# Moving one block of input loads from behind head group 1 to behind head group 3

## What was changed

The block with the output weights, `x`, the biases and the first expert's weights (nine transfers) leaves the loop over head groups, where it stood behind the stack loads of group 1, and stands behind the loop, so that it is issued after the stack loads of group 3. Nothing else changes; no wait is added or taken away, and the step order is the same.

```diff
                     if b == 1:
                         for k in range(2):
                             load_stack(a, k)
-                    if (a, b) == (1, 1):
-
-                        for dst, name, s in ((w_o, "w_o", late_in), (rms_col, "rms_col", late_in),
-                                             (head_mean, "head_mean", late_in), (x_res, "x", late_in),
-                                             (gamma, "gamma", late_in), (b1_sb, "b1", b_in), (b2_sb, "b2", b_in)):
-                            sp.dma_start(dst[:], t[name]).then_inc(s, 16)
-                        for e in range(W_EARLY):
-                            sp.dma_start(w1_sb[e][:], t["w1"][e]).then_inc(w_in[e], 16)
-                            sp.dma_start(w2_sb[e][:], t["w2"][e]).then_inc(w_in[e], 16)
-
-
+
+
+                for dst, name, s in ((w_o, "w_o", late_in), (rms_col, "rms_col", late_in),
+                                     (head_mean, "head_mean", late_in), (x_res, "x", late_in),
+                                     (gamma, "gamma", late_in), (b1_sb, "b1", b_in), (b2_sb, "b2", b_in)):
+                    sp.dma_start(dst[:], t[name]).then_inc(s, 16)
+                for e in range(W_EARLY):
+                    sp.dma_start(w1_sb[e][:], t["w1"][e]).then_inc(w_in[e], 16)
+                    sp.dma_start(w2_sb[e][:], t["w2"][e]).then_inc(w_in[e], 16)
                 sp.wait_ge(scores_ready, NU * H)
```

## The computation

```python
A1, A2 = softmax(causal(Q1 @ K1.T * s)), softmax(causal(Q2 @ K2.T * s))     # per head
O = (A1 - lam * A2) @ V
O = O / sqrt(mean(O * O) + EPS) * rms_scale * (1 - LAMBDA_INIT)             # per head
x = layernorm(X + concat(O) @ Wo.T)
xn, sn = rmsnorm(x) * norm_gamma, rmsnorm(slot_embeds) * slot_norm_gamma
logits = einsum(xn, sn)                                                     # 512 x (8 experts * 128 slots)
slots = einsum(xn, softmax(logits, rows))
eo = gelu(slots @ w1 + b1) @ w2 + b2                                        # per expert
out = layernorm(x + softmax(logits, slots) @ eo)
```

## The kernel as it stood

| what | value |
|---|---|
| median time | 261.59 us |
| profiled execution, and its span | 260.48 us, 258.7 us |
| busy share of the span: TensorE, VectorE, ScalarE, GpSimd | 86%, 77%, 61%, 29% |
| busy in 80 to 100 us: TensorE, VectorE, ScalarE | 19.94, 19.85, 18.63 us of 20 |
| DMA in 50 to 60 us, in 80 to 100 us | 368 GB/s, 81 GB/s |
| issue to landing: `w_o`, `x`, `gamma` | 8.4, 8.5, 8.6 us |
| scaling of `w_o` on GpSimd (L873) | starts at 95.32, takes 1.17 us |
| next step of GpSimd, `inv_rms` (L877) | starts at 99.44 after 2.95 us idle |
| TensorE transposes (L532) at 104.21 us | after 0.82 us idle, released by GpSimd |

### One profiled run, no edit

One profiled execution on the slowest core, in us unless ns is written; L12 is line 12 of the kernel. 1 busy time (PEld: TensorE's weight loads), 2 busy tenths in 40 slices (PEclk: granted clock), 3 DMA queues, 4 the chain that ended last, 5 costly groups with the idle time before them and its releaser, 6 DMA issues.

```text
span 258.7 us, 4390 instructions; the slowest of 8 cores (256.3 to 258.7 us)
## 1 busy us (share of the span) xinstructions
PE 222.5 (86%) x1560; PEld 182.3 (70%) x1560; DVE 198.0 (77%) x410; ACT 157.9 (61%) x446; POOL 74.7 (29%) x97
## 2 busy tenths in 40 slices
PE   0696666999879999899999959998997999999990
PEld 0572343876657777787797727777897999899990
DVE  2061657687899999999863385894899999999955
ACT  1010467687889998898874044884666499795100
POOL 5009001011212446543824072000000039094004
PEclk9999796899999999999999986999999999999997
DMA  6978859995972830000079920000049498000002
GB/s 125 330 219 182 154 182 179 276 399 210 186 164 71 180 59 4 0 4 0 4 267 285 342 82 1 0 3 0 0 168 315 181 337 302 3 0 0 3 0 82
DMA packets 10966, 34.27 MB, mean 132 GB/s; under 512 B 1600, under 2 KB 2624, under 8 KB 8640
## 3 DMA queue, kind: packets, MB, share of 16 engines
q1 hardware_dynamic: 10080, 31.17, 41.6%
q10 hardware_dynamic: 864, 2.82, 3.8%
HBM read 29.26 MB, written 4.72 MB: 131 GB/s over the span
## 4 chain that ended last, share of the span: by engine, by line
DVE 37%; PE 37%; DMA 15%; ACT 5%; issue 4%; POOL 2%; SPq 0%; POOLq 0%; DVEq 0%; ACTq 0%
DMA qk_scr<-stage 9%; DVE neg_max L968 7%; PE psum L532 6%; DVE w_lo L1094 5%; PE psum L480 4%; PE psum L507 3%; DMA w_qk<-in_w_qk 3%; DVE h_hi L1086 3%; DVE max_run L1098 3%; DVE prob L989 3%; DMA k_stack<-qk_scr 3%; PE psum L553 3%; DVE h_lo L1087 3%; DVE logits L1117 2%; PE psum L588 2%
## 5 line engine op out<-in xcount | busy, mean ns | idle before, releaser
L747 ACT ACTIVATE prob<-psum,neg_max 128x512 f32<-128x512 f32 (+3 forms) x128 | 65.8, 538 | 9.9 <-DVE neg_max L968 9.4
L507 PE MATMUL psum<-k_stack,q_stack 128*128 128x512 f32 (+3 forms) x128 | 40.8, 387 | 8.3 <-ACT prob L747 7.0
L968 DVE TENSOR_REDUCE neg_max<-psum 128x1 f32<-128x384 f32 (+1 forms) x96 | 43.3, 498 | 5.9 <-PE psum L517 5.0
L532 PE MATMUL psum<-ident,prob 128*128 128x128 f32 x320 | 42.6, 274 | 0.8 <-POOL prob L847 0.8
L532 PEld LDWEIGHTS psum<-ident,prob 128*128 128x128 f32 x320 | 35.9, 142 | 1.8 <-issue 1.0
L507 PEld LDWEIGHTS psum<-k_stack,q_stack 128*128 128x128 f32 x128 | 21.9, 197 | 19.9 <-ACT prob L747 14.0
L847 POOL TENSOR_TENSOR prob<-prob,weight 128x128 f32<-128x128 f32 (+1 forms) x32 | 15.8, 514 | 67.1 <-DVE weight L983 66.8
L663 PE MATMUL psum<-slots_t,w 128*128 128x128 f32 x256 | 30.0, 275 | 0.9 <-ACT slots_t L791 0.9
L663 PEld LDWEIGHTS psum<-slots_t,w 128*128 128x128 f32 x256 | 29.3, 192 | 1.2 <-issue 1.1
L480 PE MATMUL psum<-x_t,w_qk 128*128 128x256 f32 x64 | 20.9, 456 | 8.5 <-DMA w_qk<-in_w_qk 8.5
L747 ACT ACTIVATION_READ_ACCUMULATOR prob<-psum,neg_max 128x1 f32 x128 | 27.6, 216 | 0.0
(11 more groups left out here) (139 smaller groups left out, 456.3 us busy)
## 6 DMA issues: line engine op xcount, KB each, us to landing
w<-in_w SPq DMA_DIRECT2D x16, 1024.0 KB, 9.4
qk_scr<-stage SPq DMA_DIRECT2D x16, 256.0 KB
q_stack<-qk_scr SPq DMA_DIRECT2D x8, 256.0 KB, 5.2
k_stack<-qk_scr SPq DMA_DIRECT2D x8, 256.0 KB, 6.2
slot_raw<-in_slot ACTq DMA_DIRECT2D x1, 1024.0 KB, 12.6
q_stack<-qk_scr SPq DMA_DIRECT2D x8, 128.0 KB, 5.3
k_stack<-qk_scr SPq DMA_DIRECT2D x8, 128.0 KB, 7.0
b_sb<-in_b SPq DMA_DIRECT2D x1, 1024.0 KB, 9.4
```

The costliest lines, as they stand in the source:

```text
L507: mm(s_bank(n)[:, col:col + KEYS[qt]], q_stack[hg % 2][:, branch, a % GH, P * qt:P * qt + P], k_stack[hg % 2][:, a % GH, 0:KEYS[qt]], star ...
L532: last = mm(t_bank(n)[:, col + P * (qt - j):col + P * (qt - j) + P], prob[a % P_SLOTS][:, branch, P_COL[qt] + P * j:P_COL[qt] + P * j + P] ...
L747: last = ac(prob[a % P_SLOTS][:, branch, P_COL[qt]:P_COL[qt] + KEYS[qt]], s_bank(n)[:, col:col + KEYS[qt]], ACT.Exp, scale=-1.0, bias=neg_ ...
L968: last = v.tensor_reduce(neg_max[:, a, branch, qt:qt + 1], s_bank(n)[:, col:col + KEYS[qt]], AX.X, ALU.min)
```

## Forecast, written ahead of the run

Attention was taken as bound by compute, with VectorE, ScalarE and TensorE nearly full. From 261.6 us, 1.1 us gained at the store wait and 0.5 us lost at MS gave 261.0 us, range 259.7 to 262.6 us.

## On the chip

The edit cost 0.56% of the run time.

The changed kernel takes 263.29 us (median of 8 runs), against 261.57 us for the kernel before, measured beside it: a ratio of 1.0056, 95% interval 1.0035 to 1.0076. It is slower by 0.56%, clear of the noise. The profiled execution took 263.04 us; its slowest core is core 1, with a span of 261.2 us. The lines of the changed kernel stand two lower in the file, so L563 is now the first reader of `head_mean` and L728 the write of a stage buffer.

A forecast was written before the change was run, and what follows sets the result against it.

The forecast's parts named there:

- ScalarE's wait for the store of a stage buffer: Before group 3's write of the first stage buffer, ScalarE idles 1.09 us; moving the loads should gain about 1.1 us.
- TensorE would wait 1.3 to 2.0 us at MS: At the head_mean matmuls, ready at 97.04 us, TensorE waits for gamma, landing at 98.3 to 99.0 us.
- GpSimd, which scales `w_o` only then, would end 0.1 to 0.7 us late: After the late loads, GpSimd scales w_o and ends 0.1 to 0.7 us behind the 99.44 us of its next step.
- Part of the wait is hidden, and 0.5 us are lost: Behind MS, TensorE's three-unit lead and 0.8 us idle at 104.2 us hide part of its wait; 0.5 us lost.
- the slack that was to hide the wait: TensorE's idle time for GpSimd at 104.2 us, put at 0.8 us, was to absorb part of the wait.
- The strongest way to the other side: TensorE's 2.0 us wait at MS is lost in full, 2.5 with slow landing, so the time becomes 263.0 us.

## Review

### Why the prediction was wrong

The main cause of the slower time: at the step MS, the product with `head_mean` for the first head group, TensorE now waits for the late loads, and on the cores that wait 1.2 us or more its clock falls to half for some 3 to 7 us behind the wait. With the loads left late and only this wait taken away, the kernel took 260.74 us, 0.9954 of before; with it, 263.29 us, 1.0056. The wait and what follows it thus cost 1.0056 / 0.9954, or 1.0%: 2.7 us (1.8 to 3.6 by the two intervals together).

- *VectorE, ScalarE and TensorE are nearly full, and ScalarE's wait for the store of a stage buffer is worth 1.1 us.* Right in mechanism and size. ScalarE's idle time behind the store is gone. With only the biases and expert weights moved, so that nothing waits at MS, the kernel took 260.78 us, 0.49% less than before, or 1.3 us (interval 0.7 to 1.9); with all nine loads late and the wait at MS taken away it is 1.2 us (0.5 to 1.9). By core, the idle time had been 0 to 1.3 us; the page showed the slowest core.
- *TensorE would wait 1.3 to 2.0 us at MS.* Nearly right. It waits 0.52 to 1.96 us, by core. The forecast was worked out from one core; the slowest of eight is what is timed, and it is one that waits long.
- *GpSimd, which scales `w_o` only then, would end 0.1 to 0.7 us late.* It did not matter: the next step of GpSimd needs the result of MS, and so was later still.
- *Part of the wait is hidden, and 0.5 us are lost.* This is the step that failed: it is 2.7 us. Two things were wrong in it. First, the sum had no term for the clock. From the start of MS, so without the wait, to the same step of the last head group, the four cores of the changed kernel with a full clock took 42.65 or 42.66 us, and the four on which it fell 43.78 to 45.43 us: 1.1 to 2.8 us more. That this is the clock and not the delay is shown by extra matmuls in front of MS. With 2.15 or 4.30 us of them in the changed kernel, MS is late on every core, the clock stays full, and the same stretch takes 42.56 to 42.59 us. In the kernel before, a delay of 2.16 us cost 3.9 us when TensorE was idle and 1.7 us when it had work.
  Second, the slack that was to hide the wait went with the change. It was the 0.82 us for which TensorE idled for GpSimd at 104.2 us. With the loads late and no wait at MS, this idle time is only 0.30 to 0.33 us, as VectorE is no longer slowed there (see the last section). VectorE, itself nearly full, then waits for MS almost as long as TensorE did: 1.87 us, against 1.96 us, on the slowest core. In the kernel before, where the slack is still there, about 1.0 us of the 2.15 us of extra work is made up by the last head group (42.58 us for the stretch, against 43.55 us).
- *The strongest way to the other side: the wait lost in full, 263.0 us.* The time was met within 0.3 us, but as the less likely case and by another sum, part delay and part clock: that it came so near is luck.

The clock was to be seen before. On the slowest core of the kernel before, TensorE waited six times between 34 and 43 us, up to 1.32 us each, with 2.06 us of work from 36 to 40 us; its granted clock is 0.61 from 40 to 44 us and 0.53 from 44 to 48 us. The Trainium skill, "TensorE: Matmul & The Clock Gate", Part 1: The HAM clock gate, puts it as "the default state is throttled, and activity releases the throttle". The traces here agree: at MS, waits of 1.19 us and more were followed by half the clock (1.2 of 2.4 GHz), while work in place of the wait kept the full one, and behind some microseconds of work it was full again, by 106 us on nearly all cores. The length of one wait does not settle it: on the slowest core of the kernel before, TensorE idled 1.36 us up to 73.57 us and kept the full clock, while on core 7 of the same execution it idled 0.60 and 0.96 us up to 62.75 and 64.76 us, and the clock was 0.50 from 66 to 68 us.

What remains open: what else, beside the length of the wait, decided on which cores the clock fell, and how delay and clock share the 2.7 us, since each core has its own mixture and the slowest of eight is timed. Filling the wait of the changed kernel with 2.15 us of work gave back 0.44%, or 1.2 us (0.4 to 1.9 by the two intervals together), but that filling also made the short waits longer, so this is a lower bound for the clock's share.

### What to carry to other kernels

A transfer that is moved out of a busy stretch has to land before its first reader on every core, the slowest included; the first reader, not the last, sets the latest place for the load, and loads that share one semaphore count as landed only with the last of them. Here a 2 KB constant was held up by 1.1 MB that TensorE read over 30 us later; issuing it first, with a semaphore of its own, turned a loss of 0.6% into a gain of 0.5%. Where TensorE leads, an idle wait can bring a stretch at half the clock behind it, here worth 1.1 to 2.8 us, and is not to be counted by its length alone.

### What the runs showed of the hardware

- At MS, a wait of TensorE that is 0.43 us longer (1.19 against 0.76 us, on two cores of the changed kernel) went with a time to the end that is over 2 us longer, as the clock fell to 0.50 behind it. Behind waits of 2.16 us at the same step all eight cores fell, to half for some 3 to 7 us; behind 2.15 or 4.30 us of work with no use, none did.
- The kernel before had a collision that the change removed by the way. GpSimd's scaling of `w_o` (1.17 us) ran beside VectorE's scaling of `prob`, and the two instructions of the latter took 2.01 us; in the changed kernel, where GpSimd waits, they take 1.15 us (timeline of VectorE, core 1, after):

```profile
94.28 1.15 DVE L987 TENSOR_SCALAR prob<-prob,weight 128x512 f32<-128x512 f32 x2
```

  The Trainium skill, "GPSIMD Engine Reference", 1. Specifications, lists GpSimd's interfaces to SBUF as shared with VectorE, with contention for VectorE instructions in a 2-port mode or with two SBUF inputs. The two durations agree with a shared interface; whether this instruction is of one of these kinds no run shows. Up to the last head group the collision is worth 0.9 us: from MS to the same step of that group, the kernel with five of the loads back at the old place, which keeps the collision (2.01 us), takes 43.53 to 43.57 us, and the one with all nine late and no wait at MS, which avoids it (1.14 us), 42.66 to 42.70 us. It does not show in the whole time, as both took 0.995 of before; why it is lost behind attention stays open.
- A float32 matmul of 512 columns occupied TensorE for 0.86 us, as two records of 0.43 us at full clock.
